# Two attentions re-tiled: only the wanted query columns with a planned pace, and a fixed map of PSUM banks

**Trace summary.** How to read it: one execution, slowest core, us unless ns; L and a number is a source line. 1 busy time by engine, 2 the same in 40 slices (tenths; PEclk the granted TensorE clock), 3 DMA queues, 4 the chain that set the end, 5 groups by cost and what they waited for, 6 DMA issues and landing times. The chain is left out here.

```text
span 1819.8 us, 33869 instructions; the slowest of 8 cores (1779.1 to 1819.8 us)
## 1 busy us (share of the span) xinstructions
PE 1618.1 (89%) x10281; PEld 939.8 (52%) x10281; DVE 1297.5 (71%) x2317; ACT 1055.4 (58%) x2033; POOL 428.8 (24%) x344
## 2 busy tenths in 40 slices
PE   3888879996899999999999779937999999999968
PEld 3666656541233433333432545427788777887522
DVE  6999955466898899999880235415888888889834
ACT  3444444330466666666668323405999999999630
POOL 5666631112001000000000233151431343313111
PEclk9999975555699999999999877766999999999858
DMA  6000002787411100000000000010000000000000
GB/s 65 2 2 2 2 18 54 126 141 125 73 33 36 40 1 1 2 1 1 2 1 1 1 1 6 6 36 1 1 1 1 2 1 1 1 1 1 1 1 10
DMA packets 49310, 36.55 MB, mean 20 GB/s; under 512 B 32397, under 2 KB 44400, under 8 KB 49073
## 3 DMA queue, kind: packets, MB, share of 16 engines
q1 hardware_dynamic: 46466, 28.44, 9.1%
q0 software_dynamic: 2352, 5.93, 1.5%
q10 hardware_dynamic: 320, 0.00, 0.0%
HBM read 21.39 MB, written 12.98 MB: 19 GB/s over the span
## 5 line engine op out<-in xcount | busy, mean ns | idle before, releaser
L918 DVE TENSOR_REDUCE t_mx<-t_ps 128x1 f32<-128x454 f32 (+1 forms) x784 | 452.0, 623 | 68.6 <-PE t_ps L735 51.5
L1031 ACT ACTIVATE rows<-t_ps 128x768 f32<-128x768 f32 (+3 forms) x550 | 363.9, 711 | 153.3 <-PE t_ps L751 147.9
L1574 DVE TENSOR_REDUCE nmx_all<-c_ps 128x1 f32<-128x792 f32 (+1 forms) x416 | 382.9, 977 | 68.2 <-PE c_ps L1484 68.2
L1651 ACT ACTIVATE c_ps<-c_ps,nmx_all 128x792 f32<-128x792 f32 (+1 forms) x416 | 371.4, 904 | 37.2 <-DVE nmx_all L1574 32.9
L1484 PE MATMUL c_ps<-c_stackq,c_stackk 128*128 128x396 f32 (+1 forms) x1664 | 371.9, 361 | 7.5 <-DVE c_stackk L1563 5.1
L1484 PEld LDWEIGHTS c_ps<-c_stackq,c_stackk 128*128 128x128 f32 (+1 forms) x1664 | 277.2, 187 | 68.1 <-issue 60.2
L735 PE MATMUL t_ps<-Ks,Qs 96*128 96x454 bf16 (+1 forms) x784 | 283.3, 382 | 19.8 <-issue 9.3
L751 PE MATMUL t_ps<-Qs,Ks 99*128 99x384 bf16 (+3 forms) x1100 | 244.7, 305 | 8.0 <-ACT rows L1031 3.5
L763 PE MATMUL t_ps<-rows,V 128*17 128x384 f32 (+3 forms) x2200 | 207.5, 447 | 1.3 <-ACT rows L1031 1.3
L735 PEld LDWEIGHTS t_ps<-Ks,Qs 96*128 96x128 bf16 x784 | 70.9, 98 | 187.1 <-issue 170.7
L751 PEld LDWEIGHTS t_ps<-Qs,Ks 99*128 99x128 bf16 (+1 forms) x1100 | 95.7, 99 | 128.5 <-issue 78.1
(11 more groups left out here) (241 smaller groups left out, 1920.9 us busy)
## 6 DMA issues: line engine op xcount, KB each, us to landing
Ks<-k_parts SPq DMA_DIRECT2D x18, 396.0 KB, 13.4
h_rows<-rows SPq DMA_DIRECT2D x6, 768.0 KB, 4.9
XH<-in_x SPq DMA_DIRECT2D x3, 729.0 KB, 13.6
k_parts<-XH SPq DMA_DIRECT2D x3, 612.0 KB
k_parts<-XH SPq DMA_DIRECT2D x3, 576.0 KB
v_rows<-V SPq DMA_DIRECT2D x2, 850.0 KB, 20.7
Qs<-q_parts SPq DMA_DIRECT2D x18, 80.0 KB, 2.8
Qs<-q_parts SPq DMA_DIRECT2D x6, 208.0 KB, 7.5
```

Of the source, the lines that this page charges most:

```text
L918: dve.tensor_reduce(mx[:, t % 2, h, k:k + 1], pb[:, 5 + n % RING, 0:min(KU, N - k * KU)], AX.X, ALU.max, negate=True).then_inc(mu_free, 1)
L1031: act.activation(prob[0:m, s % 2, 2 * pair:2 * pair + 2, 0:w], pb[0:m, 2 * pair:2 * pair + 2, 0:w], ACT.Exp).then_inc(p_full, 1)
L1574: dve.tensor_reduce(nmx_all[0:w, G, n:n + 1], pb[0:w, r:r + 2, 0:KC], AX.XY, ALU.max, negate=True).then_inc(max_done, 1)
L1651: act.activation(block_of, block_of, ACT.Exp, bias=nmx_all[0:w, G, n:n + 1], accum_out=es_all[0:w, G, n:n + 1]).then_inc(exp_done, 1)
```

**Timings so far.**

- time of an execution, median of 3: 1822.46 us
- span of the profiled execution, slowest core: 1819.8 us
- spans of the eight cores: 1779.1 to 1819.8 us
- busy over the span: TensorE, VectorE, ScalarE, GpSimd: 1618.1, 1297.5, 1055.4, 428.8 us
- of 700 to 750 us (first attention): TensorE, VectorE, ScalarE: 49.83, 45.74, 33.98 us
- of 1400 to 1450 us (second attention): TensorE, VectorE, ScalarE, GpSimd: 49.37, 42.74, 46.26, 18.92 us
- granted clock of TensorE, 400 to 450 / 450 to 500 / 500 to 550 us: 0.50 / 0.60 / 1.00

**Reference program.**

```python
def _L0_attn_ref(x, W_qkv, b_qkv, W_proj, b_proj):
    qkv = (jnp.einsum('bnc,oc->bno', x, W_qkv) + b_qkv).reshape(B, N, 3, h, d).transpose(2, 0, 3, 1, 4)
    q, k, v = (qkv[0], qkv[1], qkv[2])
    attn = jax.nn.softmax(jnp.einsum('bhnd,bhmd->bhnm', q, k) * SCALE, axis=-1)
    out = jnp.einsum('bhnm,bhmd->bhnd', attn, v).transpose(0, 2, 1, 3).reshape(B, N, C)
    return jnp.einsum('bnc,oc->bno', out, W_proj) + b_proj

def _L1_attn_ref(x, Wqkv, bqkv, W0, b0):
    qkv = x @ Wqkv + bqkv
    q, k, v = jnp.reshape(qkv, (3, b, n, d, h))
    score = jnp.einsum('bnqh,btqh->bnth', q, k) * d ** (-0.5)
    attn = jax.nn.softmax(score, axis=1)
    av = jnp.einsum('bnnh,bnqh->bnqh', attn, v)      # only the diagonal of attn is used
    return av.reshape(b, n, d * h) @ W0 + b0

h = concat([_L0_tok_ref(x, ...), txt], axis=1)
h = h + _L0_attn_ref(_layernorm(h), ...)
h = h + _L0_ffn_ref(_layernorm(h), ...)
h = h + _L1_attn_ref(_layernorm(h), ...)
h = h + _L1_ffn_ref(_layernorm(h), ...)
```

**Change tried.** In the first attention the chunks cover only the wanted columns of each list (528, 528, 1632 and 528), and the three tiles of which only 16 rows are wanted pack the four heads into one unit, 7 units instead of 28. The rate of the units is worked out for each chunk from what later chunks need. The late projections of queries come earlier. In the second attention a tile has seven matmul blocks of up to 152 x 3 columns instead of eight of 132 x 3; unit u of a tile always lies in banks 2u and 2u + 1, the last one in bank 6 alone, and chunks and diagonals have bank 7. There is one chunk or diagonal a tile. VectorE copies the keys' chunks, ScalarE the queries'; the copies have two buffers, and GpSimd splits them chunk by chunk.

```diff
-CHUNKED = ((3, 2), (2, 3), (3, 3, 3, 2, 2), (3, 2))
+WIDTHS = ((256, 272), (256, 272), (384, 416, 416, 416), (256, 272))
+LEFT = (4, 9, 27)
+LEFT_ROWS = 32
...
-        late_unit = lambda n: 60 + 4 * n
+        late_unit = lambda n: 26 + 4 * n
...
+        units_of = lambda t: NU if t in LEFT else UNITS
         for t in range(QT):
-            for j in range(UNITS):
-                if t and j == ROWS_AFTER:
+            for j in range(units_of(t)):
+                if t and j == min(ROWS_AFTER, units_of(t) - 1):
...
+                        if t in LEFT:
+                            k0, k1 = j * KU, min((j + 1) * KU, N)
+                            for h in range(G0):
+                                last = pe.matmul(pb[LEFT_ROWS * h:LEFT_ROWS * (h + 1), bank, 0:k1 - k0],
+                                                 Qs[0:ROWS, h, t * P:t * P + LEFT_ROWS], K[0:ROWS, h, k0:k1],
+                                                 start=True, stop=True, tile_position=(0, LEFT_ROWS * h))
...
+                begun = [sum(CH_[i][3] for i in range(c)) * NT for c in range(nchunk + 1)]
+                due = [b - 2 * CH_[c - 1][3] for c, b in enumerate(begun)]
+                needed = [ready(c) for c in range(nchunk)] + [len(ITEMS)]
...
                 for c in range(nchunk):
+                    pace = max((needed[i] - n) / (due[i] - begun[c]) for i in range(c + 1, nchunk + 1))
+                    first, weight = n, 0
...
-                        weight += CH_[c][3] // P
-                        end = first + int(PACE * weight)
+                        weight += CH_[c][3]
+                        end = first + int(pace * weight)
...
-CH = 132
-QCHUNKS = 2 * GI // CH
-PJ = 136
-NCHUNKS = 3 * NG // PJ
-UT = QCHUNKS // 2
-RC = 4
-DIAG = ((0, 4), (4, 7), (7, 10), (10, RT))
+CH = 152
+UT = 4
+KW = 3 * CH
+Q_PARTS = [("q", at, min(CH, 2 * GI - at)) for at in range(0, 2 * GI, CH)]
+K_PARTS = [("k", at, NG // 4) for at in range(0, NG, NG // 4)]
+DIAG = ((0, 7), (7, RT))
...
+            ITEMS += [("unit", t * UT), ("unit", t * UT + 1), SPECIAL[t], ("unit", t * UT + 2), ("unit", t * UT + 3)]
+        block_of = lambda w, u: pb[0:w, 2 * u:2 * u + 2, 0:KW] if len(places(u)) == 2 else pb[0:w, 2 * u, 0:3 * places(u)[0][1]]
+        SIDE = 7
...
+                    wait(pe, exp_done, G * UH + n - UT + 1)
...
+                    dve.tensor_copy(part_of(yk, G, at, w), pb[:, bank, 0:3 * w].rearrange("p (j i) -> p j i", j=3)).then_inc(yk_ready, 1)
...
+                        for n in range(NCHUNKS):
+                            higher(G, n)
+                            lower(G, n)
```

More of the change, by code:

```diff
@@ L462, in stack_parts, with phase_t @@
     sp.wait_ge(s["in"], 48)
-def phase_t(nc, io, XH, hT, Ks, V, Qs, rows, G, consts, eps, later):
+def phase_t(nc, io, XH, hT, Ks, V, Qs, rows_all, G, consts, eps, later):
     with ExitStack() as ctx:
@@ L488, in phase_t @@
         identh = sb("identh", [P, P], BF16)
+        rows = rows_all[:, 0:NT * 2 * C].rearrange("p (t a c) -> p t a c", t=NT, a=2)
         sq = sb("sq", [P, 2, 3, C])
@@ L500, in phase_t @@
         O = XH[:, 0:QA]
-        prob = rows[:].rearrange("p t a c -> p (t a c)")[:, 0:2 * G0 * QC].rearrange("p (s h n) -> p s h n", s=2, h=G0)
+        prob = rows_all[:, 0:2 * G0 * WIDEST].rearrange("p (s h n) -> p s h n", s=2, h=G0)
         pb = ctx.enter_context(nc.psum_tensor("t_ps", [P, 8, 512], F32))
@@ L548, in phase_t @@
             s = SLOT[p] if SLOT[p] is not None else SLOT[0]
-            for size in CHUNKED[p]:
-                CH_.append((Ks[:, s], V[:, s], t * P, size * P))
-                t += size
+            at_col = t * P
+            for w in WIDTHS[p]:
+                CH_.append((Ks[:, s], V[:, s], at_col, w))
+                at_col += w
         nchunk = len(CH_)
@@ L579, in rows_to_dram @@
                 def rows_to_dram(k):
-                    flat = rows[:].rearrange("p t a c -> p t (a c)")
+                    flat = rows.rearrange("p t a c -> p t (a c)")
                     for half, (i, t0, t1) in enumerate(((HALF, 0, 3 * HALF), (per, 3 * HALF, NT - 1))):
@@ L659, in _ @@
                     ap=v_row_of[:, 0:1], axis=0)).then_inc(kv_in, 16)
+                pool.wait_ge(o_read, 1)
+                for p in range(len(TILES)):
+                    pool.memset(O[:, col0[p] + sum(WIDTHS[p]):col0[p + 1]], 1.0)
             @block.tensor
@@ L739, in item @@
                         pe.wait_ge(n_ready, t + 1)
-                        for h in range(G0):
+                        for h in range(1 if t in LEFT else G0):
                             last = pe.matmul(pb[M0:M0 + 3, bank, h * P:(h + 1) * P], nsp[:, t % 2, h, :], identh[:], start=True, stop=True)
@@ L770, in _ @@
                 pe.wait_ge(v_ready, n_ck)
-                n, weight = 0, 0
+                n = 0
                 def items_to(end):
@@ L1435, in phase_c, with await_part @@
         flat = lambda y: y[:].rearrange("p j n -> p (j n)")
+        SPECIAL = [("chunk", n) for n in range(NCHUNKS)] + [("diagonal", n) for n in range(len(DIAG))]
         ITEMS = []
         for t in range(RT):
[L1439 to L1444, removed]
-        UH = RT * UT
-        off = lambda c: c // (QCHUNKS // 2) * NG + c % (QCHUNKS // 2) * CH
+            ITEMS += [("unit", t * UT), ("unit", t * UT + 1), SPECIAL[t], ("unit", t * UT + 2), ("unit", t * UT + 3)]
+        count = {"q": len(Q_PARTS), "k": len(K_PARTS)}
+        order = lambda G: CHUNKS if G else CHUNKS_0
+        parts_ready = {"q": yq_ready, "k": yk_ready}
+        def await_part(eng, G, n):
+            kind = order(G)[n][0]
+            eng.wait_ge(parts_ready[kind], G * count[kind] + sum(k == kind for k, _, _ in order(G)[:n + 1]))
+        UH = RT * UT
+        last_col = lambda c: order(0)[c][1] + order(0)[c][2] + (order(0)[c][0] == "k") * 2 * NG
+        places = lambda u: [(at, min(CH, 2 * GI - at)) for at in range(2 * u * CH, min(2 * (u + 1) * CH, 2 * GI), CH)]
+        block_of = lambda w, u: pb[0:w, 2 * u:2 * u + 2, 0:KW] if len(places(u)) == 2 else pb[0:w, 2 * u, 0:3 * places(u)[0][1]]
+        SIDE = 7
+        part_of = lambda y, G, at, w: y[:, G % 2, :, at:at + w]
         with nc.Block() as block:
@@ L1459, in _, with chunk, diagonal @@
             def _(pe):
-                def chunk(G, c, bank):
-                    col = c * PJ
+                def chunk(G, n, bank):
+                    kind, at, w = order(G)[n]
+                    col = at + (kind == "k") * 2 * NG
                     for part in range(3):
-                        last = pe.matmul(pb[:, bank, part * PJ:(part + 1) * PJ], wh[:, G, part, :],
-                                         xqkv[:, col:col + PJ], start=True, stop=True)
+                        last = pe.matmul(pb[:, bank, part * w:(part + 1) * w], wh[:, G, part, :],
+                                         xqkv[:, col:col + w], start=True, stop=True)
                     last.then_inc(pj_full, 1)
-                def diagonal(G, d, bank):
+                def diagonal(G, d):
                     if d == 0:
@@ L1472, in diagonal, with unit @@
                         w = P if t < RT - 1 else RLAST
-                        last = pe.matmul(pb[0:w, bank, t - DIAG[d][0]:t - DIAG[d][0] + 1], flat(prod)[:, t * P:t * P + w], ones[:],
+                        last = pe.matmul(pb[0:w, SIDE, t - DIAG[d][0]:t - DIAG[d][0] + 1], flat(prod)[:, t * P:t * P + w], ones[:],
                                          start=True, stop=True)
                     last.then_inc(dg_full, 1)
-                def unit(buf, n, r):
+                def unit(G, n):
+                    buf = G % 2
                     t, u = divmod(n, UT)
+                    wait(pe, exp_done, G * UH + n - UT + 1)
                     w = P if t < RT - 1 else RLAST
@@ L1481, in unit, with await_side @@
                         rows = stackq[:, buf, q, :].rearrange("p (j n) -> p j n", j=3)
-                        for half in range(2):
-                            c = 2 * u + half
-                            last = pe.matmul(pb[0:w, r + half, 0:KC], stackk[:, buf, t * P:t * P + w], rows[:, :, off(c):off(c) + CH],
+                        for half, (at, n_q) in enumerate(places(u)):
+                            last = pe.matmul(pb[0:w, 2 * u + half, 0:3 * n_q], stackk[:, buf, t * P:t * P + w], rows[:, :, at:at + n_q],
                                              start=(q == 0), stop=(q == 1))
                     last.then_inc(s_full, 1)
[L1488 to L1496, removed]
+                def await_side(G, t):
+                    if G and t == 0:
+                        pe.wait_ge(dg_read, G * len(DIAG))
+                    elif t > NCHUNKS:
+                        pe.wait_ge(dg_read, G * len(DIAG) + t - NCHUNKS)
+                    elif t and G < H1 - 1:
+                        await_part(pe, G + 1, t - 1)
                 pe.wait_ge(loaded, 16 * 6)
@@ L1512, in _ @@
                     last.then_inc(x_turned, 1)
```

(103 more changed lines are left out.)

86 lines of the change are left out of this document (36 added, 50 removed).

**After the run.** Change in run time: -4.3%.

The changed kernel takes 1739.94 us (median of four runs, 1739.18 to 1741.03) where the kernel before takes 1822.3 us: a ratio of 0.9571, 95% interval 0.9544 to 0.9597. The forecast was 1786 us.

The account below looks back on a forecast made before the run. VectorE was taken to limit the first loop's early chunks, TensorE the second attention. Booking 24 us for the first attention, 10 for fewer matmuls and some 3 for side work gave 1786 us, range 1758 to 1810.

Parts of the forecast that it names:

- 49 us by TensorE's durations of one step: First attention's loop: TensorE alone would lose 37 us by fewer columns and another 12 by 63 fewer items; not expected in full.
- VectorE to become the limit: First loop up to the fifth chunk: at the denser planned pace VectorE, at some 0.605 us an item, limits instead of TensorE.
- 481 us for the new loop against about 506 for the old one: First loop by the plan: 240 us to the fifth chunk, then 120, 90 and 31; 25 us less than the old loop.
- some 12 us for an earlier start: First attention's scores start at about 470 instead of 482.55 us: late queries move later and 26 fewer items stand ahead.
- 13 for rings closer to their limits: First attention: taken off the loop's gain and earlier start, leaving 24 us booked, because rings run closer to both engines' limits.
- The rival in which VectorE needs 0.70 us an item: First loop: 0.70 us an item instead of 0.605, 683 items cost 65 us more, about 1850 us; chance of slower 0.07.
- the fixed part of a matmul: Second attention, TensorE full: 14 wider matmuls a tile instead of 16 save about 45 ns each over 104 tiles, 10 us.
- 3 us for one chunk fewer a head and evenly spread side work: Second attention: one projection chunk fewer a head and side work spread evenly give some 3 us more.

**Why the prediction was wrong.**

The kernel became faster, as forecast, but by 82 us where 36 were forecast, and 1739.94 us lies below the range of 1758 to 1810. Both stages were priced at about half. Stage times here are those of core 5.

**The main cause.** The first attention gave 52.5 us of it, and most of that is work that was left out. With the wanted columns alone, 3216 instead of 3584, its loop ended 33.4 us earlier (1014.0 to 980.6 us): 18.2 us in the loop itself and 15.2 by an earlier start. With the three short tiles packed, 749 items instead of 812 (an item is a unit, or the copy of a tile's maxima), the loop took another 20.6 us less, of which 15.4 show at its end (965.2). The planned pace and the earlier late queries were worth 1.9 us with the old columns and items. The second attention gave 29 us with the same columns of scores: side work in a PSUM bank of its own and one side item a tile let the engines wait less (VectorE's wait for scores fell from 65.0 to 26.0 us), and taking back either cost more than the 29 us (74 and 49).

**The first loop: the old loop's length.** The prediction first added up 49 us by TensorE's durations of one step, 37 for the columns and 12 for the items. Then it expected VectorE to become the limit (0.605 us an item) and counted 481 us for the new loop against about 506 for the old one, so 25 us. With some 12 us for an earlier start, less 13 for rings closer to their limits, it booked 24 us for the stage.

The limit was right over much of the new loop, and its count nearly so. Up to the end of the fifth chunk 240 us were counted and 246.0 measured (471.23 to 717.21 us); three of these five chunks took 0.58 to 0.59 us an item, and VectorE was busy 39.43 of 40 us in the second. The whole loop took 494.0 us, 13 more than counted. The step that failed is the old loop: the trace has it from 482.55 to 1017.72 us, 535 us, 29 more than counted. How its 506 us were added up isn't said. The one step that was read, 2.11 us, held three units; a whole chunk of 384 columns took 56.4 us (795.73 to 852.15) for 25 steps with 89 items, 3.6 a step, so 2.26 us a step. The difference of the two counts lost 16 of the 41.2 us that the loop gave. The second failing term is the 13 us taken off for the rings: no row stood for it, and it didn't come. The two add up to 29 us, and the stage gave 28.5 more than was booked.

The sum of 49 us that was set aside was nearer, but not term by term: in the loop the columns gave 18.2 us for its 37, and the items 20.6 for its 12. Items are dear where VectorE is full: the 43 left out of the first five chunks gave 16.6 us, 0.39 each, and the other 20 gave 4.0, 0.20 each.

The earlier start came as said, 11.3 us for some 12, but by one of its two reasons only. With the late queries moved and the old chunks, scores started at 481.3 us, against 480.9 without. The first chunk of two tiles instead of three puts fewer items ahead of the scores, 29 by the kernels' order where 26 were counted; without packing and with the narrow chunks scores started at 466.1 us.

The rival in which VectorE needs 0.70 us an item didn't come: the loop's 683 items would then alone have cost 65 us more.

**The second attention: the wrong limit.** The prediction called TensorE full and priced the change by the fixed part of a matmul, two fewer a tile at 45 ns, 10 us, and 3 us for one chunk fewer a head and evenly spread side work (the projections' chunks and the diagonals). No run shows the 45 ns: matmuls that follow each other without a wait start 0.182 us apart at 396 columns, 0.208 at 456 and 0.108 at 216 on average, which at 0.42 ns a column leaves some 18 ns besides the columns. And with two matmuls a tile put back and the columns the same, the kernel took 1739.71 us and the stage 424.3 us against 423.8: TensorE had time to spare. At 0.182 us, 16 matmuls are 2.9 us, where the prediction read 3.4 us of work.

What the busy time hid is the ring. In the kernel before, units, chunks and diagonals take turns at four places of two PSUM banks, and TensorE starts an item only once the one four places back has been read. Where diagonals stood, a side item started 0.30 to 0.37 us after the exponential four items back had ended, and four units took 3.39 us of TensorE (1482.49 to 1485.88 us), which is the way of one unit through three engines: 1.06 us to VectorE's start, 1.08 to ScalarE's, 0.90 of exponential and 0.35 back. A head has 52 units and 16 side items; 68 places at 3.39 us for four make 57.6 us, and the head in the trace takes 57.23 (1490.00 to 1547.23 us). Part of that agreement is luck. Where the diagonals stand the rule gives 16.95 us for 20 places, and 16.93 were measured; where the chunks stand it gives 28.8 us for 34 places and 27.86 were measured; and 14 units without side work took 12.44 us instead of 11.9. In the last two stretches ScalarE was busy for 26.43 and 12.27 us, close to full. So the ring is shown at the diagonals, and how much of the rest it cost, and how much ScalarE's own work, stays open.

In the changed kernel the side items take no place, one falls in each tile, and a head takes 53.26 us (1411.00 to 1464.26). VectorE's wait for scores fell from 65.0 to 26.0 us. ScalarE, busy for 422.5 of 452.8 us before and for 402.6 of 423.8 after, stays the engine nearest its limit, TensorE's modelled busy time aside. Part of what it lost are the keys' copies, which VectorE took over. With them back on ScalarE the stage took 6 us more on this core, 0.7 to 3.3 on the others, and the kernel 3 us more, which is all that is due to the split copies.

With the old ring's waits put back into the changed kernel, side work still in its own bank, the stage took 497.9 us instead of 423.8: its wider units hold a place longer, 3.80 us for four. With the chunks two to a tile again it took 472.4: the spread that was priced within 3 us is one of the two things on which the stage rests. Each of these two, undone alone, costs more than the whole 29 us, so they can't be shared out as separate gains: the wider units need the bank apart, and one bank for side work needs one side item a tile. A bank apart in the old kernel, with all its eight banks in the ring, wasn't tried.

The Trainium skill, in "Perfetto Trace Analysis", section "Identifying the Most-Contended Engine", says that the busy share of matmuls is no good measure of how near TensorE is to its limit, since they are pipelined. This case's trace agrees: through four diagonals of the kernel before (1530.30 to 1547.23 us) TensorE counts as busy for 16.79 of 16.93 us, while 64 matmuls at 0.182 us and the four diagonals at 0.78 to 0.95 us from start to start add up to some 15 us, an estimate of the time that it needed.

**What to carry to other kernels.**

When TensorE, VectorE and ScalarE hand units round through a ring, count the places that a head uses, side items included, multiply by the time that one unit holds a place, and compare the product with the busy time of the fullest engine, stretch by stretch. Where the ring is the longer, give side work a place of its own and spread it before making TensorE's work smaller. Look for the wait in the starts (here 0.30 to 0.37 us after the item four places back was read), not in TensorE's idle time. Read both ends of a stage off the trace before a difference of two modelled lengths is believed: here one was 13 us short and the other 29. And take nothing off a sum for a limit that no row shows, as with the 13 us for the rings.

**What was not expected of the hardware.**

The fixed part of a matmul of this kind is small at the full clock (granted 1.00), although each has its own weight load of 128 columns: where none waits they start 0.108 us apart at 216 columns, 0.182 at 396 and 0.208 at 456, about 0.42 ns a column and 18 ns besides. And a step's price per column hardly fell with wider chunks: with three units in each, 2.11 us for 384 columns is 5.5 ns a column and 2.21 us for 416 is 5.3.
